# Expert rows fetched a tile ahead, the token list made by one-hot matmuls, and one more remainder in four on VectorE

**Profiler page.** How to read it: one execution, slowest core, us unless ns; L and a number is a source line. 1 busy time by engine, 2 the same in 40 slices (tenths; PEclk the granted TensorE clock), 3 DMA queues, 4 the chain that set the end, 5 groups by cost and what they waited for, 6 DMA issues and landing times.

```text
span 1320.2 us, 30316 instructions
## 1 busy us (share of the span) xinstructions
PE 1097.5 (83%) x10845; PEld 1017.6 (77%) x10849; DVE 774.4 (59%) x1821; ACT 634.0 (48%) x1649; POOL 570.2 (43%) x1212
## 2 busy tenths in 40 slices
PE   5998999999999898499999995858595868597985
PEld 5885777777777787499999995858595768597885
DVE  6996998988899744164444443443443623445433
ACT  4665898888888742153333332332332512334321
POOL 5662788878888633500000021442333332443422
PEclk9999999999999899699999997988797978799988
DMA  5998545547444006613111013121303131311110
GB/s 192 313 312 250 139 138 141 141 116 237 129 132 131 14 13 128 14 30 132 33 33 33 25 37 108 45 101 47 119 32 115 36 119 32 119 40 33 41 33 32
DMA packets 131459, 129.24 MB, mean 98 GB/s; under 512 B 10512, under 2 KB 120464, under 8 KB 131344
## 3 DMA queue, kind: packets, MB, share of 16 engines
q1 hardware_dynamic: 118656, 89.43, 24.3%
q0 software_dynamic: 12688, 38.30, 8.7%
HBM read 89.79 MB, written 37.90 MB: 97 GB/s over the span
## 4 chain that ended last, share of the span: by engine, by line
issue 34%; PE 29%; POOL 14%; DVE 9%; DMA 5%; ACT 5%; POOLq 1%; SPq 1%; ACTq 0%; DVEq 0%
PE s_ps L498 4%; PE s_ps L500 4%; PE s_ps L499 4%; DMA out_dram<-x_rows,index_x 4%; POOL rows L1344 3%; POOL scrap L127 2%; POOL x_rows L1344 2%; PE pt_ps L1185 2%; PE s_ps L1075 2%; ACT probs L737 2%; PE pt_ps L1187 2%; PE pt_ps L1186 2%; DVE s_ps L828 2%; DVE neg_max L833 2%; POOL out_dram L1351 2%
## 5 line engine op out<-in xcount | busy, mean ns | idle before, releaser
L498 PE MATMUL s_ps<-s_h_hi,w_lo 128*128 128x256 f32 x1152 | 326.0, 283 | 1.3 <-issue 1.1
L499 PE MATMUL s_ps<-s_h_lo,w_hi 128*128 128x256 f32 x1152 | 324.2, 281 | 0.0
L500 PE MATMUL s_ps<-s_h_hi,w_hi 128*128 128x256 f32 x1152 | 322.9, 280 | 0.0
L127 POOL TENSOR_TENSOR scrap<-scrap 128x1 f32<-128x1 f32 x323 | 73.5, 230 | 571.1 <-DVE x_rows L1476 251.1
L498 PEld LDWEIGHTS s_ps<-s_h_hi,w_lo 128*128 128x128 f32 x1152 | 217.6, 189 | 1.9 <-issue 1.9
L500 PEld LDWEIGHTS s_ps<-s_h_hi,w_hi 128*128 128x128 f32 x1152 | 218.6, 190 | 0.0
L499 PEld LDWEIGHTS s_ps<-s_h_lo,w_hi 128*128 128x128 f32 x1152 | 218.3, 189 | 0.1
L1417 ACT ACTIVATE gelu<-s_ps 128x256 f32<-128x256 f32 x160 | 61.3, 383 | 224.1 <-PE s_ps L500 222.9
L737 ACT ACTIVATE probs<-s_ps,neg_max 128x128 f32<-128x128 f32 x512 | 149.4, 400 | 7.9 <-DVE neg_max L833 7.8
L900 DVE TENSOR_TENSOR a<-gelu,s_ps 128x256 f32<-128x256 f32 x128 | 53.9, 421 | 164.3 <-ACT gelu L790 152.6
L790 ACT ACTIVATE gelu<-s_ps 128x256 f32<-128x256 f32 x128 | 49.3, 385 | 207.7 <-PE s_ps L500 180.7
(11 more groups left out here) (232 smaller groups left out, 3454.2 us busy)
## 6 DMA issues: line engine op xcount, KB each, us to landing
w_raw_next<-in_W POOLq DMA_DIRECT2D x21, 1024.0 KB, 7.2
qk_scratch<-qk_hilo SPq DMA_DIRECT2D x16, 1024.0 KB, 4.7
q_stack<-qk_scratch SPq DMA_DIRECT2D x128, 128.0 KB, 2.9
k_stack<-qk_scratch SPq DMA_DIRECT2D x128, 128.0 KB, 3.0
v_scratch<-v_rows SPq DMA_DIRECT2D x16, 400.0 KB, 2.8
v_win<-v_scratch SPq DMA_DIRECT2D x32, 200.0 KB, 3.4
x_res<-in_x SPq DMA_DIRECT2D x16, 256.0 KB, 2.9
h_rows_scratch<-h SPq DMA_DIRECT2D x32, 128.0 KB, 2.9
```

What stands on the lines that cost most here:

```text
L127: return nc.gpsimd.tensor_tensor(g.scrap[:, cell:cell + 1], g.scrap[:, 1:2], g.scrap[:, 1:2], ALU.add)
L498: nc.tensor.matmul(out, l_lo, r_hi, start=(i == 0), stop=False)
L499: nc.tensor.matmul(out, l_hi, r_lo, start=False, stop=False)
L500: last = nc.tensor.matmul(out, l_hi, r_hi, start=False, stop=(i == n - 1))
```

**Starting point.**

- median of 3 runs: 1326.72 us (1319.83 to 1332.11)
- profiled execution: 1321.8 us, span 1320.2 us
- granted TensorE clock, mean of the span: 0.929
- busy share of PE, PEld, DVE, ACT, POOL: 83%, 77%, 59%, 48%, 43%
- chain that ended last, by engine: issue 34%, PE 29%, POOL 14%, DVE 9%, DMA 5%, ACT 5%

**Computes.**

```python
mod = (silu(c) @ wmod).reshape(2, 6, 1, 256)
sa, ca, ga, sb, cb, gb = mod[:, 0], mod[:, 1], mod[:, 2], mod[:, 3], mod[:, 4], mod[:, 5]
ga, gb = sign(ga) * max(|ga|, 0.25), sign(gb) * max(|gb|, 0.25)
h = layernorm(x) * (1 + ca) + sa
x = x + ga * (window_attention(h @ Wq.T, h @ Wk.T, h @ Wv.T) @ Wo.T)
h = layernorm(x) * (1 + cb) + sb
geglu = lambda t, w1, w2, w3: (gelu(t @ w1) * (t @ w2)) @ w3
idx = argmax(h @ Wg)                        # one expert for each of the 4096 tokens
x = x + gb * (geglu(h, w1s, w2s, w3s) + geglu(h, W1[idx], W2[idx], W3[idx]))
```

**Modification.** In the expert stage GpSimd gathers the rows of the first tile ahead of its loop, and each pass gathers the rows of the tile after it, as soon as TensorE has transposed those of its own. The list of tokens is laid out by tiles, not by experts. It is made on the chip: VectorE compares the high and the low part of each slot with all numbers, TensorE sums 64 one-hot matmuls into PSUM, and VectorE copies the list out; the scatter into the table and its read-back are gone. In the attention `rest_on_pe(n)` is now true of one step in four, not of two.

```diff
+        nc.gpsimd.tensor_copy(index_h[:], g.ids[:, 0:SUB]).then_inc(s["index_h_ready"], 1)
+        pool.wait_ge(s["index_h_ready"], 1)
+        gather("h_rows", index_h, rows, "rows_in")
+
-        def body(i, slot, nxt, e, first):
-            at = pool.snap(pool.to_reg(e * (T // P) + (i - first) * SUB))
-            pool.wait_ge(s["h_transposed"], i)
+        def body(i, slot, nxt):
+            at, after = pool.snap(pool.to_reg(i * SUB - SUB)), pool.snap(pool.to_reg(i * SUB))
+            pool.wait_ge(s["h_transposed"], i + 1)
             apart_on_pool(nc, g, 9)
-            nc.gpsimd.tensor_copy(index_h[:], g.ids[:, ds(at, SUB)]).then_inc(s["index_h_ready"], 1)
-            pool.wait_ge(s["index_h_ready"], i)
+            nc.gpsimd.tensor_copy(index_h[:], g.ids[:, ds(after, SUB)]).then_inc(s["index_h_ready"], 1)
+            pool.wait_ge(s["index_h_ready"], i + 1)
             apart_on_pool(nc, g, 10)
             gather("h_rows", index_h, rows, "rows_in")
             pool.wait_ge(s["x_ready"], i)
...
-            nc.gpsimd.tensor_copy(index_x[:], index_h[:]).then_inc(s["index_x_ready"], 1)
+            nc.gpsimd.tensor_copy(index_x[:], g.ids[:, ds(at, SUB)]).then_inc(s["index_x_ready"], 1)
...
-        pool.wait_ge(s["h_transposed"], end)
-        apart_on_pool(nc, g, 16)
-        gather("h_rows", index_h, rows, "rows_in")
...
+    def rest_on_pe(n):
+
+
+        return n % QUADS == 1
...
-            if p % 2 == 0 and live(k - 1):
+            if live(k - 1) and rest_on_pe(k - 1):
                 leave_rest(k - 1)
...
-            if p % 2 and live(k - 1):
+            if live(k - 1) and not rest_on_pe(k - 1):
                 low(k - 1)
...
-            if p % 2 == 0 and live(k - 1):
-                act.wait_ge(s["rest_left"], k // 2)
-                nc.scalar.activation(flat(pt[:, (k - 1) % RING, 1]), pt_ps[:, 1], ACT.Copy).then_inc(s["odd_lo_done"], 1)
+            if live(k - 1) and rest_on_pe(k - 1):
+                act.wait_ge(s["rest_left"], rests(k - 1))
+                nc.scalar.activation(flat(pt[:, (k - 1) % RING, 1]), pt_ps[:, 1], ACT.Copy).then_inc(s["act_lo_done"], 1)
...
-        pool.wait_ge(s["slots_ready"], 1)
-        for c in range(CHUNKS):
-            scatter_tokens(c)
-        pool.wait_ge(s["scattered"], 16 * CHUNKS)
-        pool.sem_inc(s["scattered_all"], 1)
...
+        def mark_high():
+
+            wide = [P, CHUNKS, HALVES]
+            route_order.step(nc.vector.tensor_tensor(g.high_is[:], number[:, 0:HALVES].unsqueeze(1).broadcast_to(wide),
+                                                     g.high[:].unsqueeze(2).broadcast_to(wide), ALU.is_equal))
+
+        def mark_parts():
+
+            wide = [P, CHUNKS, HALVES]
+            nc.vector.tensor_tensor(g.chunk_at[:], g.high_is[:], chunk_value.unsqueeze(2).broadcast_to(wide), ALU.mult
+                                    ).then_inc(s["parts_ready"], 1)
+            nc.vector.tensor_scalar(g.part_at[:], g.high_is[:], part_value, None, ALU.mult).then_inc(s["parts_ready"], 1)
+
+        def mark_low(n):
+
+            wide = [P, PART, P]
+            cols = slice(n * PART, (n + 1) * PART)
+            nc.vector.tensor_tensor(g.low_is[:, cols], number.unsqueeze(1).broadcast_to(wide),
+                                    g.low[:, cols].unsqueeze(2).broadcast_to(wide), ALU.is_equal
+                                    ).then_inc(s["low_ready"], 1)
...
+        def list_tokens(n):
+
+            pe.wait_ge(s["low_ready"], n + 1)
+            if n == 0:
+                pe.wait_ge(s["parts_ready"], 2)
+            for c in range(n * PART, (n + 1) * PART):
+                nc.tensor.matmul(rows_ps[:, 0:HALVES], g.low_is[:, c], g.chunk_at[:, c], start=(c == 0), stop=False)
+                ins = nc.tensor.matmul(rows_ps[:, 0:HALVES], g.low_is[:, c], g.part_at[:, c], start=False,
+                                       stop=(c == CHUNKS - 1))
+            if c == CHUNKS - 1:
+                ins.then_inc(s["listed"], 1)
```

More of the change, by code:

```diff
@@ L57 @@
 ROUTE_AT = QUADS * (CHUNKS + 3)
-IDS_AFTER = 7
-IDS_AT = FIRST_TILE + IDS_AFTER * KF
-ROUTED = ((0, CHUNKS),)
+LIST_AT = ROUTE_AT + 6
+HALVES = SUB * (TILES_MAX + 1)
+PART = CHUNKS // 4
 TURN = 4
@@ L137, in setup @@
     zeros = g.zeros
-    dummy = g.no_token
     col_ps = g.rows_ps
@@ L160, in sync @@
         sp.wait_ge(zeroed, 1)
-        sp.dma_start(dram["table"].rearrange("(p n) o -> p (n o)", p=P), dummy).then_inc(g.pad_out, 16)
         for name in ("h_rows", "x_mid"):
@@ L184, in pool_later @@
         order(nc.gpsimd.memset(g.ones[:], 1.0))
-        order(nc.gpsimd.memset(g.held_before[:], 0.0))
         for e in range(E):
             order(nc.gpsimd.memset(g.less_eight[:, e:e + 1], float(e - E)))
-            order(nc.gpsimd.memset(g.starts[:, e:e + 1], float(e * T)))
         order(nc.gpsimd.tensor_copy(g.identb[:], g.ident[:]))
@@ L192, in pool_later @@
         order.step(nc.gpsimd.memset(g.pick[:], 1.0))
-        order.step(nc.gpsimd.iota(dummy, pattern=[[1, 2 * P]], base=T, channel_multiplier=0))
         pool.sem_inc(zeroed, 1)
-        order(nc.gpsimd.iota(g.number[:], pattern=[[P, CHUNKS]], base=0, channel_multiplier=1))
+        order(nc.gpsimd.iota(g.counts[:, 0:P], pattern=[[1, P]], base=0, channel_multiplier=0))
+        order(nc.gpsimd.iota(g.counts[:, P:P + CHUNKS], pattern=[[P, CHUNKS]], base=P, channel_multiplier=0))
+        order(nc.gpsimd.iota(g.counts[:, P + CHUNKS:P + CHUNKS + HALVES].rearrange("p (i h) -> p i h", h=SUB),
+                             pattern=[[0, HALVES // SUB], [P, SUB]], base=T + P, channel_multiplier=1))
+        order.step(nc.gpsimd.iota(g.counts[:, P + CHUNKS + HALVES:], pattern=[[0, 1]], base=0, channel_multiplier=1))
+        order(nc.gpsimd.tensor_copy(g.counts_f[:], g.counts[:]))
         for head in range(2):
@@ L549, in attend @@
     h_t = t.sb("h2_t", [P, KD, P])
-    top, chosen_f, held, onehot, in_batch = g.top, g.chosen_f, g.held, g.onehot, g.in_batch
-    whole, tiles, tile_sums, bounds, listed, listed_f = g.whole, g.tiles, g.tile_sums, g.bounds_f, g.listed, g.listed_f
+    top, chosen_f, held, onehot, in_all = g.top, g.chosen_f, g.held, g.onehot, g.in_all
+    whole, tiles, tile_sums, bounds = g.whole, g.tiles, g.tile_sums, g.bounds_f
     s_ps, pt_ps, o_ps, rows_ps = g.s_ps, g.pt_ps, g.o_ps, g.rows_ps
@@ L557, in attend @@
     rows_of_tile = t.sem("rows_of_tile")
-    names = ("scored", "joined_ready", "max_ready", "exp_done", "p_transposed", "hi_done", "even_lo_done", "rest_left",
-             "odd_lo_done", "prev_done",
+    names = ("scored", "joined_ready", "max_ready", "exp_done", "p_transposed", "hi_done", "dve_lo_done", "rest_left",
+             "act_lo_done", "prev_done",
              "pv_done", "v_minus_ready", "o_used", "att_ready", "att_transposed", "att_t_ready", "projected",
@@ L563, in attend @@
              "hi_split", "lo_split", "h_parts_ready", "gu_done", "gelu_done", "mul_done", "a_hi_done", "a_ready",
-             "y_step", "y_used", "xs_ready", "x_mid_out", "chosen", "ranked", "rank_used", "slots_ready", "scattered",
-             "counted", "tile_h_transposed", "tile_h_hi", "scattered_all", "listed_in", "listed_cast", "list_turned", "bounds_ready")
+             "y_step", "y_used", "xs_ready", "x_mid_out", "chosen", "ranked", "low_ready", "parts_ready",
+             "tile_h_transposed", "tile_h_hi", "listed", "bounds_ready")
     s = {n: t.sem("a_" + n) for n in names}
@@ L578, in tile_step, with rests @@
         return divmod(k - FIRST_TILE, KF) if 0 <= k - FIRST_TILE < KF * STEPS else (None, None)
+    def rest_on_pe(n):
+        return n % QUADS == 1
+    def rests(n):
+        return (n + QUADS - 1) // QUADS
     def live(n):
@@ L643, in sync @@
                 load_weights(sp, g.raw_next, *(dram[n][0] for n in ("W1", "W2", "W3")), g.next_in)
[L644 to L647, removed]
             store_shared(sp, i - 2)
@@ L658, in select_prev @@
             slot = n % RING
-            if n % 2:
-                pool.wait_ge(s["odd_lo_done"], n // 2 + 1)
+            if rest_on_pe(n):
+                pool.wait_ge(s["act_lo_done"], rests(n))
             else:
-                pool.wait_ge(s["even_lo_done"], n // 2 + 1)
+                pool.wait_ge(s["dve_lo_done"], n + 1 - rests(n))
             at_least(pool, s["pv_done"], n - 2)
@@ L704, in modulate @@
             assert order.n == 1
[L706 to L712, removed]
+        pool.wait_ge(g.pad_out, 16 * 2)
         for k, c, p in steps():
@@ L733, in exps @@
             at_least(act, s["p_transposed"], n - 2)
-            at_least(act, s["rest_left"], (n - 2) // 2)
+            at_least(act, s["rest_left"], rests(n - 3))
             own, _ = quad(n)
@@ L837, in low @@
             dve.wait_ge(s["hi_done"], n + 1)
-            nc.vector.tensor_tensor(flat(pt[:, n % RING, 1]), pt_ps[:, 0], flat(pt[:, n % RING, 0]),
-                                    ALU.subtract).then_inc(s["even_lo_done"], 1)
```

(129 more changed lines are left out.)

**Outcome.** Change in run time: -15.0%.

| | before | after |
|---|---|---|
| median | 1324.31 us (4 runs, 1319.83 to 1332.11) | 1125.93 us (4 runs, 1124.38 to 1129.70) |
| profiled execution, span | 1321.8 us, 1320.2 us | 1129.7 us, 1128.1 us |
| granted TensorE clock, mean of the span | 0.929 | 0.983 |
| busy share of PE, PEld, DVE, ACT, POOL | 83%, 77%, 59%, 48%, 43% | 93%, 86%, 71%, 55%, 48% |

The ratio of the times is 0.8501, with a 95% interval of 0.8452 to 0.8550. The same kernel timed again later took 1125.68 us, ratio 0.8509 (0.8463 to 0.8555). It is faster by 198 us, and the forecast of 1180 us (1150 to 1212) was too high.

The account below looks back on a forecast made before the run. TensorE was taken to bound the expert stage, waiting for gathered rows, and to be busiest in the attention. 1326.7 - 130 - 9 + 5 - 5 = 1188 us, forecast as 1180 us for a steadier clock, range 1150 to 1212.

Parts of the forecast that it names:

- the expert term: Expert stage: TensorE's 138.1 us wait for gathered rows nearly all goes, about 8 us given back; -130 us.
- next limits: Expert stage: VectorE's weight split in an expert's first tile and ScalarE's evacuations give back about 8 us.
- The clock: TensorE: steadier products should keep the clock up, so the forecast is 1180 us, slightly below the sum of 1188 us.
- Both corrections: The about 8 us given back to next limits in the expert stage, and the forecast of 1180 us below 1188 us.
- the routing term: Stretch 530 to 580 us: removing the scatter gains 9 us, the new compares and 64 small matmuls cost about 5 us.
- the remainders moved to VectorE: Attention: 32 moved remainders cost VectorE 22 us and relieve TensorE, with VectorE nearing 95%; counted as -5 us.
- The feared way to the other side: Fetched-ahead rows queue behind weight loads, the wait returns whole, VectorE adds 22 us: about 1349 us; slower by over 1%: 0.02.

Follow-up runs that it names:

- run 8: Not a run label: 8 counts waits in the changed kernel with the gather put back where it was, which took 1298.41 us.

**Why the prediction was wrong: the wait was priced, the slow clock behind it was not.**

The main cause of the measured 198 us is that GpSimd gathers each tile's rows a tile ahead, before it waits for the result of the tile at hand. With the gather alone put back, and all else left changed, the kernel took 1298.4 us instead of 1125.9: 172.5 us of the gain.

Right: that TensorE sets the end in the expert stage, that it waited 138.1 us there for rows, and that this wait would vanish. Its idle time in that stage fell by 138.4 us, and no wait for rows is left.

Wrong, and the step that failed: the expert term of the sum, put at -130 us, measured -171 us. It was made of 138 us of waiting less 8 us for next limits. The clock was outside the sum, which came to 1188 us; it was only a reason to forecast 1180 us. Both corrections were mis-sized. The sum took 139 us off, the two profiles differ by 192 us; of the missing 53 us the expert term makes up 41, the routing term 13.

- The 8 us did not come. Between the first and the last transposes of the expert stage TensorE is busy 332.21 us of 332.30. VectorE's weight split and ScalarE's evacuations, which were to give the next limits, fit beside it.
- The clock was worth some 30 us. Before the change TensorE's busy time in the expert stage was 391.8 us, after it 358.9 us, for the same matmuls; the granted clock rose from 0.87 to 1.00. With the gather put back late, but TensorE given spare matmuls that fill each wait, the kernel took 1269.5 us against 1298.4 us without them, although the gather still stands behind the result of an earlier tile: 28.9 us of the 172.5 are the low clock after idle time, the other 143.6 us the wait and what hangs on it. With the spare matmuls the stretch of a tile from the transposes of the rows to the gating of the result shrank from a mean of 7.96 us to 6.50 us.

The granted clock is the share of full speed that TensorE is allowed; its two levels are 1.2 and 2.4 GHz, and the profile's 0.50 in a wait and 1.00 in steady work are these. The Trainium skill's page "TensorE: Matmul & The Clock Gate", section "HAM oscillation — how this bites in real kernels", describes this pattern: a kernel that waits for DMA in every tile starts every tile slow and pays the transition each time, not once. This trace agrees for most tiles, not for all: of the 20 waits of the kernel before 13 were followed by four transposes that took 1.1 us, where steady work takes 0.6 us, and 7 by transposes that took 0.66 us.

It could have been read beforehand. The profile of the kernel before had transposes of rows at a mean of 383 ns in the expert stage, against a median of 272 ns in the shared stage, and the down products' first matmul at a mean of 322 ns against 291 ns for the same shape in the shared stage. A stage with long waits and slow matmuls of one shape has a second term to its price.

Too small as well: the routing, put at -4 us (half of an 18 us gap gained, 5 us paid for the new compares and matmuls). The shared stage became 16.7 us shorter; TensorE's one stop of 16.4 us is gone from the trace. Whether the scatter caused that stop stays open. With the scatter put back beside the new list the kernel took 1134.9 us, 9 us more than without, but its trace has no such stop. That run did not read the table back, which the kernel before did. What the new compares and matmuls cost was not measured alone.

Right in size: the remainders moved to VectorE, put at -5 us. The attention became 4.9 us shorter between the two profiles, and with the remainders shared as before the kernel took 1131.8 us, 5.9 us more. The times show it better than the stretch, which lasts 335.2 to 339.8 us in six traces with the new sharing and 341.3 and 339.9 us in two with the old. VectorE took over as the busiest engine there, 94.78 us of 100 against TensorE's 92.94, so a further step of this kind should have little left to win; none was run.

The feared way to the other side was that rows fetched ahead would queue behind weight loads and be waited for again. In six of the 20 tiles the gather does go out just behind weight loads, and its issue ends only 7.0 to 8.0 us before TensorE uses the rows. That is less than half of a tile of 17 to 18 us, not the whole tile that the prediction put between issue and use, and still no wait is left.

**What to carry to other kernels.**

When an engine that issues transfers works in program order, look at what stands ahead of the next gather in its loop: here it was the result of an earlier tile, and issuing the gather ahead of that wait removed TensorE's 138 us of waiting. Price a wait of TensorE as the wait plus the slower matmuls behind it; to see it, compare the mean duration of one shape in stages with and without waits, and the granted clock of the stage. If a wait can't be removed, a few long spare matmuls in front of the late operand can recover the second part (28.9 us here). Up to 120 short ones per tile recovered nothing here; they were also too short in total for the long waits, so that few long ones are better for being few is not shown.

**What the runs showed of the hardware that was not expected.**

Short waits cost clock too. In the run with the gather put back, a tile whose wait was 2.70 us had its four transposes at 1.11 us, and the stretch up to the gating took 7.78 us; tiles with waits near 16 us took 8.8 to 9.5 us. With the waits filled the first of these took 6.42 us. So the short wait of 2.70 us was followed by a loss of another 1.36 us, half its own length. It is not so each time: of the 13 waits of 2.45 to 3.12 us in that run 8 were followed by transposes of 1.1 us and 5 by ones of 0.66 us.

With 120 short matmuls added to the first tile of an expert and 18 to the others, TensorE stopped for 3.3 and 3.2 us at two turns of its loop of three turns over the experts, with no releaser in the trace. In the 4 us behind either stop its granted clock was 0.50. With 17 and 3 long matmuls in their place there was no such stop. The cause was not looked into.
